# A graph layer on one core: the source logits of the last 67 edge columns gathered by GpSimd

### What is the reference?

```
xp = (x @ W).reshape(N, H, C)                # N=3125 nodes, 4 heads of 256
a_src = einsum('nhc,hc->nh', xp, att_src)    # one logit per node and head
a_dst = einsum('nhc,hc->nh', xp, att_dst)
e = leaky_relu(a_src[src] + a_dst[dst], 0.2) # 50000 edges, sorted by dst
m = segment_max(e, dst);  ee = exp(e - m[dst])
z = segment_sum(ee, dst); alpha = ee / z[dst]
out = relu(segment_sum(xp[src] * alpha, dst) + bias)
```

### What was edited?

`UNITS` becomes 65, so one-hot units cover the first 325 columns (`SIDE`); the units are spread as 4 beside tile 0, 6 beside tiles 1 to 10, and 1 beside tile 11. The other 67 columns (`SIDE_COLS`) get their logits from 67 indirect DMAs on POOL, each of which reads for 128 edges a row of 8 numbers (32 bytes) from `d_node` in DRAM into `side`. POOL issues 19 of them ahead of the first `divide`, and 16 behind each of the first three `multiply`. `spread_heads` in tile 12 waits for all of them and copies their first four numbers into `asrc`; the scaling by `table_inverse` is then done on the first 325 columns alone. The places of a tile on DVE stay seven; the last has no unit. Tables that hold one number for each column shrink from 400 to 330 (`SPAD`), the transposed low digits from 512 to 384.

```
-UNITS = -(-EC // UCOLS)
+UNITS = 65
+SIDE = UNITS * UCOLS
+SIDE_COLS = EC - SIDE
...
-            src1 = sb("src1", [P, SPAD], I32)
+            src1 = sb("src1", [P, EC], I32)
...
-            nc.scalar.activation(lo_turned[:, :], hist_ps[:, :], ACT.Copy).then_inc(src_lo_kept, 1)
+            nc.scalar.activation(lo_turned[:, :], hist_ps[:, 0:LO_ROWS], ACT.Copy).then_inc(src_lo_kept, 1)
...
-    FIRST_UNITS, NEXT_UNITS, BUSY = 4, 7, 11
+    FIRST_UNITS, NEXT_UNITS, PLACES, BUSY = 4, 6, 7, 11
+    SIDE_AHEAD, SIDE_TURN = 19, 16
...
-        asrc = sb("asrc", [P, UNITS * UCOLS, HEADS])
+        asrc = sb("asrc", [P, EC, HEADS])
+        side = sb("side", [P, SIDE_COLS, 2 * HEADS])
...
+            def sources(columns):
+                for c in columns:
+                    gather(side[:, c, :], d_node, src1[:, SIDE + c:SIDE + c + 1], side_in)
+
+            sources(range(0, SIDE_AHEAD))
             divide(0)
             for t in sorted(quant):
...
                 multiply(o)
+                at = SIDE_AHEAD + SIDE_TURN * o
+                sources(range(min(SIDE_COLS, at), min(SIDE_COLS, at + SIDE_TURN)))
                 if o + 1 < KC:
                     divide(o + 1)
...
             def spread_heads():
-                nc.vector.tensor_scalar(edge, edge, table_inverse[:, :], None, ALU.mult)
+                dve.wait_ge(side_in, 16 * SIDE_COLS)
+                nc.vector.tensor_scalar(asrc[:, 0:SIDE, :], asrc[:, 0:SIDE, :], table_inverse[:, :], None, ALU.mult)
+                nc.vector.tensor_copy(asrc[:, SIDE:EC, :], side[:, :, 0:HEADS])
...
-                for s in range(NEXT_UNITS):
+                for s in range(PLACES):
```

More of the change, by code:

```diff
@@ L575, in _ @@
             dve.wait_ge(src_in, 16 * 5)
-            own.link(nc.vector.tensor_scalar(digit[:, 0:SPAD], src1[:, :], P - 1, None, ALU.bitwise_and))
+            own.link(nc.vector.tensor_scalar(digit[:, 0:SPAD], src1[:, 0:SPAD], P - 1, None, ALU.bitwise_and))
             nc.vector.memset(src_lo[:, SPAD:LO_ROWS], 0.0)
@@ L579, in _ @@
             dve.sem_inc(src_lo_ready, 1)
-            own.link(nc.vector.tensor_scalar(digit[:, 0:SPAD], src1[:, :], 7, None, ALU.logical_shift_right))
+            own.link(nc.vector.tensor_scalar(digit[:, 0:SPAD], src1[:, 0:SPAD], 7, None, ALU.logical_shift_right))
             own.link(nc.vector.tensor_copy(src_hi[:, :], digit[:, 0:SPAD]))
@@ L926, in project @@
         first_in = sem("first_in")
+        side_in = sem("side_in")
         ends_in = sem("ends_in")
```

### What did one profiled run look like?

The page is one execution under the profiler, slowest core; times in us unless marked ns, Lnnn a source line. Parts: engine busy times, 40 slices in busy tenths (PEclk is TensorE's granted clock), DMA queues, the critical chain, the costliest instruction groups (busy, mean ns, idle before and its releaser), DMA issues. The chain is left out here.

```text
span 1380.6 us, 29656 instructions
## 1 busy us (share of the span) xinstructions
PE 1286.5 (93%) x10194; PEld 901.2 (65%) x10194; DVE 1089.6 (79%) x2255; ACT 1005.5 (73%) x2253; POOL 679.2 (49%) x610
## 2 busy tenths in 40 slices
PE   7898888889999969999999899999998699999997
PEld 5776444544444458888888788888887244444553
DVE  6998899889883478888888788888886977777771
ACT  3566987886455568889998789988996566666662
POOL 1000731111227477777777777777774344444441
PEclk9899999999999989999999999999999899999999
DMA  7686586443355579999999999999999477777743
GB/s 256 227 298 197 148 311 223 159 159 116 132 208 190 227 252 383 388 360 376 366 380 369 384 396 383 367 362 342 385 359 383 152 184 189 192 186 190 191 111 53
DMA packets 110549, 363.62 MB, mean 263 GB/s; under 512 B 20204, under 2 KB 20988, under 8 KB 110148
## 3 DMA queue, kind: packets, MB, share of 16 engines
q0 software_dynamic: 66048, 225.15, 46.9%
q1 hardware_dynamic: 40996, 135.71, 28.7%
q10 hardware_dynamic: 3360, 0.91, 0.2%
HBM read 299.78 MB, written 72.85 MB: 270 GB/s over the span
## 5 line engine op out<-in xcount | busy, mean ns | idle before, releaser
L1786 PE MATMUL sum_ps<-xg,wgt 128*128 128x256 f16 x4992 | 560.4, 273 | 16.3 <-DMA xg<-d_xp,tables 9.2
L1757 ACT ACTIVATE wgt<-hot,tables 128x128 f16<-128x128 f16 x1664 | 502.2, 388 | 73.5 <-DVE hot L1701 64.6
L1786 PEld LDWEIGHTS sum_ps<-xg,wgt 128*128 128x128 f16 x4992 | 472.3, 98 | 72.5 <-DMA xg<-d_xp,tables 9.8
L1682 POOL DMA_INDIRECT xg<-d_xp,tables x404 | 417.4, 1033 | 128.2 <-issue 121.7
L1555 PE MATMUL xp_ps<-acc 128*128 128x512 f16 x1152 | 265.9, 382 | 8.3 <-DVE acc L1110 4.1
L1741 DVE TENSOR_TENSOR acc<-sum_ps,acc 128x1024 f32 x220 | 268.8, 1222 | 1.8 <-issue 1.6
L2184 PE MATMUL fmm_ps<-xg,tables 128*128 128x512 f16 x1200 | 263.1, 379 | 1.4 <-DVE tables L2013 1.4
L2184 PEld LDWEIGHTS fmm_ps<-xg,tables 128*128 128x128 f16 x1200 | 117.3, 98 | 137.9 <-issue 1.9
L1555 PEld LDWEIGHTS xp_ps<-acc 128*128 128x128 f16 x1152 | 108.5, 98 | 126.3 <-DVE acc L1145 5.1
L1712 DVE TENSOR_TENSOR wgt<-hot,tables 128x512 f16<-128x512 f16 x416 | 157.5, 417 | 0.0
L1740 DVE TENSOR_TENSOR zsum<-z_ps,zsum 128x8 f32 x220 | 36.2, 165 | 98.6 <-PE z_ps L1796 97.5
(11 more groups left out here) (326 smaller groups left out, 1602.3 us busy)
## 6 DMA issues: line engine op xcount, KB each, us to landing
d_xnT<-acc SPq DMA_DIRECT2D x25, 512.0 KB, 3.7
tables<-d_lo SPq DMA_DIRECT2D x40, 320.0 KB, 4.2
own_row<-d_own SPq DMA_DIRECT2D x25, 512.0 KB, 5.3
wdT<-in_x_dram SPq DMA_DIRECT2D x24, 512.0 KB, 5.1
acc<-d_xnT SPq DMA_DIRECT2D x24, 512.0 KB, 5.3
d_xp<-acc SPq DMA_DIRECT2D x24, 512.0 KB, 2.8
d_own<-acc SPq DMA_DIRECT2D x24, 512.0 KB, 4.3
xr<-in_x_dram SPq DMA_DIRECT2D x24, 512.0 KB, 6.6
```

The costliest lines, as they stand in the source:

```text
L1682: nc.gpsimd.indirect_dma_start(out=xg[s][u][:, :, :].rearrange("p a n -> p (a n)"), out_offset=None, in_=d_xp, in_offset=bass.IndirectOffs ...
L1757: last = nc.scalar.activation(wgt[k % WB][:, u, h, :], hot[k % TURN][:, u, :], ACT.Copy, scale=col(numT[:, h, :], u, q))
L1786: last = nc.tensor.matmul(sum_ps[s][:, h * C:(h + 1) * C], w[:, u, a * HEADS + h, :], x[u][:, b, h * C:(h + 1) * C], start=(u == 0 and h % ...
```

### How fast was the old version?

| | |
|---|---|
| median of 3 runs | 1378.39 us (1376.91 to 1381.05) |
| profiled execution, its own time | 1382.31 us |
| its span in the trace | 1380.6 us |
| busy in the span: PE, DVE, ACT, POOL | 93%, 79%, 73%, 49% |
| granted TensorE clock, mean | 0.982 of full |
| project | 134 to 484 us |

### What was expected?

DVE was taken to bound tiles 1 to 10, PE and ACT close behind. 8.0+6.6+3.3+1.8-1.2=18.5 us, from the median 1378.39 to 1360 us; range 1352 to 1372.

### What happened to the run time?

New time over old: 0.9871, so faster.

The changed kernel takes 1361.42 us, median of 5 runs (1359.53 to 1365.19), beside 1378.83 us (1376.91 to 1381.05) of the kernel before in 5 runs. The ratio is 0.9871, 95% interval [0.9856, 0.9886]: 1.3% faster. Predicted were 1360.0 us, in a range of 1352 to 1372. The same kernel in a second comparison took 1363.22 us (1359.21 to 1363.94), ratio 0.9867 [0.9849, 0.9886].

What follows compares the result with a forecast made beforehand.

Steps and rivals of the forecast that it cites:

- DVE bounds tiles 1 to 10, 1.7 us a unit: Project: PE mostly waits for DVE's collect; one unit less gains 1.6 us a tile, 8.0 in tiles 1 to 5.
- The third unit's wait for ACT in tiles 8 and 10: PE waits 1.1 us for one-hots made within the tile; tiles take 14.2 us, a gain of 1.0 each.
- Tiles 7 and 9: PE waits for ACT's one-hots, made behind keep_w and grid_w; 15.4 us against 17.23, a gain of 1.8 each.
- Tile 6: Gain of 1.0 us, taken the same as for tiles 8 and 10; it also has a chain of scales.
- Tile 11: PE alone, with one unit left: 11.7 us in place of 15.00, a gain of 3.3.
- the wait ahead of tile 14: PE's 1.83 us wait for tile 14's bias goes, as DVE reaches spread_heads some 4 us before tile 11 ends: gain 1.8.
- What is added: Costs of 1.2 us in all: grid_w delay 0.3, digit loads 0.5, copy in tile 12 0.2, missed hand-overs 0.2.
- The side transfer: 67 gathers on POOL at 1.28 to 1.40 us each, landed at 311 to 313, spread_heads due at 313: barely in time.
- It just fits: POOL: a divide and multiply turn plus 16 gathers takes 27 to 30 us, against 29.6 for two tiles.
- The rule that speaks against this: Skill page: DVE locks GpSimd out of writing DMA descriptors; at 3.1 us a gather, some 90 us slower.
- ACT as the bound at 0.5 a tile: Rival for tiles 1 to 10: ACT's lateness is passed on, only about 0.5 us a tile gained, 1370 us; chance 0.15.
- The slower case: Rival: gathers held up by DVE delay divides and spread_heads, slower from 1.76 us a column; 1388 to 1418 us; chance 0.07.

Runs made afterwards that it cites:

- the one-hots first: Changed kernel with ACT making each tile's first batch of one-hots ahead of its copies x_top and keep_w: 1362.07 us, ratio 0.9873.
- the place empty: Changed kernel with PE's six units behind chunks 0, 1, 3, 4, 5 and 6 of a tile in place of 0 to 5: 1360.39 us, ratio 0.9866.
- Moving the masks: Changed kernel with DVE preparing the mask of a coming batch at odd units instead of even ones, nothing else: 1360.25 us, ratio 0.9859.
- places kept in tile 6: Changed kernel with PE's units behind chunks 0, 1, 3, 4, 5, 6, except tile 6, which keeps 0 to 5: 1360.25 us, ratio 0.9854.
- places and masks: Changed kernel with PE's units behind chunks 0, 1, 3 to 6 (tile 6 keeps 0 to 5) and masks at odd units: 1357.80 us, ratio 0.9840.
- all three: Changed kernel with units behind chunks 0, 1, 3 to 6 (tile 6: 0 to 5), masks at odd units, first one-hots ahead of ACT's copies: 1356.49 us.

### Why was the prediction right?

**DVE bounds tiles 1 to 10, 1.7 us a unit** (8.0 for tiles 1 to 5): 8.06. The unit's price on DVE was the right one. That DVE is the bound there is shown by the two edits that remove PE's waits of 1.03 us for one-hots in tiles 3 and 4: PE then waits for DVE, and these tiles take as long as before the edit.

**The third unit's wait for ACT in tiles 8 and 10** (14.2): 14.22 and 14.21, with waits of 1.03 as against the 1.1 worked out. That this wait is the bound there is shown by the two edits that remove it in different ways: 13.59 with the one-hots first, 13.01 with the place empty.

**Tiles 7 and 9** (15.4): 15.79 and 15.77, the one part that fell short, 0.8 us. In tile 9 the sum followed ACT and PE and left DVE out: a mask falls beside POOL's multiply, 2.00 us at 281.56, and PE waits 0.39 for DVE at 284.35. Moving the masks gave 15.43. The prediction had read one long mask in the trace before, beside the divide of tile 5; there were more, two of them in tile 9:

```profile
290.49 1.21 DVE L1117 TENSOR_TENSOR mask<-src_hi,iota_t 128x250 bf16<-128x250 bf16 x1
...
295.84 1.46 DVE L1117 TENSOR_TENSOR mask<-src_hi,iota_t 128x250 bf16<-128x250 bf16 x1
```

In tile 7 the mechanism was wrong, and that 15.4 came near is luck. PE doesn't wait for one-hots in it at all. Its transposes wait 1.69 us for DVE's chain of scales (245.19, 1.65 behind the border), which the sum did not have, and from there PE works without a wait: 1.65, 0.9 for the transposes, 10.4 for the products, 2.6 for six units and 0.2 to the border are 15.8. With the masks moved that wait is 1.89 and the tile 15.99.

**Tile 6** (gain 1.0): 0.87, by another road than the one taken over from tiles 8 and 10: PE waits 1.23 us for DVE's `largest` in it, as it did before (1.20), and not for one-hots.

**Tile 11** (11.7) and **the wait ahead of tile 14** (1.8): 11.68 and 1.80. Two experiments show the cause, one that gets both without the rest, and one that gives the wait back by moving four units. The cover was smaller than forecast. DVE was to reach the scaling 3.9 us ahead of the end of tile 11 and reached it 2.4 ahead, since `x_rest` took 2.82 us (308.88) beside POOL's multiply and not some 1.2; 2.4 were enough.

**What is added** (-1.2): nothing measurable, for the gathers by two experiments. This makes up for the 0.8 us missed above; the sum of 18.5 against 18.8 is closer than its parts.

**The side transfer.** The pace is 1.25 us where 1.28 to 1.40 was taken. The 19 gathers end at 212.0, forecast 216.9 to 219.2: tile 1 began 2.4 us earlier, and POOL was free at 187.1, sooner than worked out. The second belongs to that execution: in the other one of the changed kernel the first gather comes 37.8 us behind the first border, not 35.2, and the 19 end at 215.0, still ahead of the divide at 216.59. The last gather is issued at 303.46, forecast 306 to 308. "It just fits" held, by 0.26 and 0.18 us at the last two divides.

**The rule that speaks against this.** The trace does show POOL held up by DVE, but for the length of one DVE operation at a time. Six of the 67 gathers took 1.13 to 2.00 us. Each of them began while DVE's L1157 was running, an operation with two inputs in SBUF that takes 1.22 us, and each ends 0.81 to 0.84 us behind that operation's end (208.71+1.23=209.94, the gather at 210.76; 255.94+1.23=257.17 and 257.99). In all they cost 4.2 us of POOL's time. Two gathers began only 0.02 and 0.01 us behind a start of L1157 (193.79 and 269.55). They kept their 0.95, and DVE's operation took 1.27. The second, on DVE and on POOL:

```profile
269.54 1.27 DVE L1157 SCALAR_TENSOR_TENSOR acc<-acc 128x1024 f16<-128x1024 f32 x1 [0.16 <-DVE asrc L1149]
```

```profile
269.55 0.95 POOL L1027 DMA_INDIRECT side<-d_node,src  x1 [0.30 <-issue]
```

The Trainium skill (SBUF — State Buffer, "SBUF: two separate sides") says of a DVE operation with two SBUF inputs and a GpSimd operation that reads SBUF that whichever starts first gets the shared port pair for its whole instruction and the other is blocked until then; that fits. The page reads its 3100 ns so too, as a wait until the end of the DVE operation plus some 115 ns. Here it is the 0.8 us above. Since a gather alone takes 0.95, it looks as if nearly the whole gather were done behind DVE's end. So it is no price for every gather. By that estimate of 3.1 us each the kernel was to be some 90 us slower; it was 17 faster.

**The rivals.** ACT as the bound at 0.5 a tile: it is the bound, in tiles 8 and 10, but one unit less was worth 1.0 there. The slower case didn't occur, yet its path and its break-even were right, as the doubled gathers show.

### What carries over to other kernels?

Where several engines pass work in turn, price a removed unit at the cost on the engine that is waited for, and then look in each tile for the next wait by adding up, from the border on, when each engine gets there; the length of a tile came out within 0.02 us where the waits of the trace after were those of the sum (tiles 8, 10 and 11), and 0.4 us off where DVE had been left out (7 and 9). Work put on an idle engine is free exactly until the next thing queued behind it is late, so work out that pace and compare it: here 1.25 us against 1.76. Before filling an idle slot with a change of places, ask whether the next wait is set by an engine that didn't get faster; then the time only moves.

### What did the runs show of the hardware?

- An operation of DVE with two inputs in SBUF and one of POOL hold each other up, and the one that comes second ends nearly its own length behind the end of the first. The mask of 0.41 us took 1.83 and 2.00 us beside POOL's divide and multiply and ended 0.26 to 0.28 us behind their ends; `x_rest` of 1.22 us took 2.82 beside a multiply and ended 1.07 behind it; a gather's 0.95 us became up to 2.00, ending 0.81 to 0.84 behind `x_rest`. A mask holds a gather up too: in the second execution of the changed kernel one that began 0.04 us into a mask took 1.19 us (207.53), ending 0.82 behind it. Masks beside gathers took 0.40 to 0.47.
- An indirect DMA of 128 rows of 32 bytes costs POOL 0.95 us and 0.30 between two. With 67 of them added or taken out, no tile from 1 to 11 moved by more than 0.07 us, with the DMA engines 73 to 77% busy in tiles 1 to 5.
- The granted clock of PE fell to 0.50 (1.2 GHz) for about 3 us behind an idle time of 2.58 us in one kernel and of 2.44 in two others (places kept in tile 6; places and masks; all three), and not behind the same 2.58 us in the one with the third place empty, whose instructions up to there have the order of the first. Where it was worked out it cost 1.7 us. What decides it was not tested.
